# The third tile's x0 operands through DRAM, in a DLRM tower with a compressed interaction network on 8 cores

## The chip, the cores and the metric

One Trainium2 chip, one launch on 8 of its cores. Each core handles 64 of the 512 batch rows and no core waits for another. The metric is the device time in microseconds of the slowest core, as the median over executions.

## The reference

64 embedding tables are looked up (16 values each), three layers of pairwise products follow, and a small tower ends in one number per batch row:

```python
e = jnp.stack([tbl_f[ids[:, f]] for f in range(64)], axis=1)   # (512, 64, 16)
x_vec = e
for W, b in ((W0, b0), (W1, b1), (W2, b2)):                      # 128 channels each
    z = einsum('bhd,bfd->bhfd', x_vec, e).reshape(B, h * 64, 16)
    x_vec = einsum('oc,bcd->bod', W, z) + b[None, :, None]
    outs.append(x_vec.sum(axis=2))
h = concatenate([concatenate(outs, axis=1), dense_ctx], axis=1)  # 384 + 16
h = maximum(h @ W_top1 + b_top1, 0)
h = maximum(h @ W_top2 + b_top2, 0)
y = h @ W_top3
```

## The kernel before

**Tiles and batches.** The 64 rows of a core times the 16 embedding values are 1024 columns, cut into 8 tiles T of 128. Layer 1 works on six batches g of tiles (BATCHES, line 44): tiles 0, 1, 2 and 3 alone, then 4 and 5 together, then 6 and 7. Tile 2 is batch g=2.

**x0, two ways.** The embeddings come by 32 indirect DMAs on GpSimd's queue (`gather`, line 308), four for each tile, into emb. Layer 1 needs them twice: shifted by multiples of 8 fields (xs), and shifted by 0 to 3 fields (pair). For the batches below SELECTED = 3, TensorE makes both by multiplying emb with columns of a 0/1 matrix: `select_shifts` and `select_pairs` (lines 664 to 685), each four matrices times two halves of 64 rows. xs is copied from PSUM to SBUF by ScalarE and VectorE (`copy_shifts`, lines 449 and 564); the pairs stay in PSUM. For the other batches SP writes emb three times over into a DRAM scratch (`store_x0`, line 261) and reads it back with the shifts as addresses into xs and pair in SBUF (`load_x0`, line 273). SP does so batch by batch (line 291), behind the eight pieces of W1, and waits for the batch's gathers ahead of its store and for the store ahead of its load.

**Layer 1.** VectorE multiplies pair by xs into z: `form(g, m)`, line 423, four products of 128x512 for a batch of one tile. Line 435 is the form whose pair operand is in PSUM (g < SELECTED), line 445 the one with both operands in SBUF. TensorE multiplies z by W0 into acc, `layer1_unit(g, m)`, line 708. ScalarE and VectorE then split the result into a high and a low part, x1_hi (line 572) and x1_lo (line 459).

**Layer 2.** For each tile T, 16 quads q of four fields: `layer2_quad(T, q)` (line 734) is three matmuls of 128x512 (lines 744, 745 and 748), into one of five PSUM banks y in turn. Each quad is scaled by x0t and summed by the engine that OWNERS names (line 63): D for VectorE, which does it in four operations (`sum_quad`, line 465), A for ScalarE, whose products (`scale_quad`, line 581) GpSimd adds up (line 364). In T=1 the pattern is DADDADDADDADDADD. TensorE reuses a bank once its quad is taken. At the end of a tile GpSimd folds its own sum and VectorE's into x2t(T) (lines 374 to 382). VectorE's first quad of tile T waits for x2t(T-2) (line 471), since it reuses that sum's buffer.

**Layer 3** multiplies x2t(T) by block-diagonal x0 (`form_blocks` on GpSimd, line 324) in `gram_of(T)` on TensorE, line 750; the tower follows at the end.

**The order** is written out by hand, as tables that say ahead of which quad (T, q) an engine does what: UNIT_AT and FORM_AT (layer-1 units and their products), SHIFTS_AT and PAIRS_AT (selections), TURN_AT (`turn_x0`, line 687, which transposes x0 for x0t), GRAM_AT, and LATE_GATHERS, by which GpSimd issues one gather behind each addition of tile T and the rest of its share behind the last. Each engine goes through its program in order; a wait holds all that stands behind it on that engine.

Of the kernel before, what the change touches and what calls it, by code (L numbers as in the profile page):

```python
# [31 lines left out]
HALVES = 2  # L32
GATHERS = CORE_B // HALVES
# [12 lines left out]
Z_SLOTS = 4  # L46


SELECTED = 3
SKIP = BATCHES[SELECTED - 1][1] * P  # L50


# [16 lines left out]

HEAD_GATHERS = 6  # L70
W1_GPSIMD = {14: (4,), 16: (6,)}
LATE_GATHERS = {0: (16, 23), 1: (23, 28), 2: (28, GATHERS)}

# [15 lines left out]
TURN_AT = {(0, 13): 1, (1, 12): 2, (2, 6): 3, (3, 4): 4, (5, 0): 5}  # L89
SHIFTS_AT, PAIRS_AT = {(0, 1): 1, (1, 1): 2}, {(0, 3): 1, (1, 3): 2}  # L90
BLOCKS_AT = {0: (0, 1), 1: (2,), 2: (3,), 3: (4,), 5: (5,)}
GRAM_AT = {(2, 4): 0, (3, 4): 1, (4, 0): 2} | {(T + 1, 13): T for T in range(3, TILES - 2)}

# [16 lines left out]
def owned(engine, tile, quads=QUADS):  # L110

    return sum(o.count(engine) for o in OWNERS[:tile]) + OWNERS[tile][:quads].count(engine) if tile < TILES else \
        sum(o.count(engine) for o in OWNERS)


def adds_before(tile):

    return owned("A", tile, 0) + tile


def build(nc, ids, tables, dense, w0a, w0b, w0sq, w1, w2, bias, bias1, wt1, wt1d, bt1, wt2, bt2, wt3, sel, mask, fold, out):
    x0_scratch = nc.dram_tensor("x0_scratch", (SEL_W, ROWS), F32, kind="Internal").ap()

    with ExitStack() as ctx:
# [3 lines left out]
        def ps(name, shape):  # L128
            return ctx.enter_context(nc.psum_tensor(name, shape, F32))

        def sem(name):
            return ctx.enter_context(nc.semaphore(name))

        def sb_twice(name, other, shape):

            with nc.sbuf_tensor(other, shape, F32) as whole:
# [56 lines left out]
        y_ps = ps("y", [P, Y_BANKS, QUAD_COLS])  # L193
        y = [y_ps[:, n, :] for n in range(Y_BANKS)]
        acc = ps("acc", [P, QUAD_COLS])
        gram_banks = ps("gram_ps", [P, ROW_GROUPS, QUAD_COLS])
# [3 lines left out]

        half = P // HALVES
        xs_ps = [[banks[:, h, 0:UNIT * half].rearrange("p (k n) -> p k n", n=half) for h in range(HALVES)]
                 for banks in (y_ps, gram_banks, gram_banks)]
        pair_ps = [banks[:, :, 0:UNITS * half].rearrange("p h (m n) -> p h m n", n=half)
                   for banks in (y_ps[:, HALVES:2 * HALVES, :], gram_banks, gram_banks)]
        fill_ps = y[4]
        turned_ps = [gram_ps[1], gram_ps[0], gram_ps[0], acc, acc, acc]

# [14 lines left out]
        gathered = [sem(f"gathered_{g}") for g in range(len(BATCHES))]  # L223
        x0_stored, x0_loaded = ([None] * SELECTED + [sem(f"x0_{s}_{g}") for g in range(SELECTED, len(BATCHES))]
                                for s in ("stored", "loaded"))
# [20 lines left out]
        def _(sp):  # L246
# [10 lines left out]
            def load_w1(k):  # L257
                cols = slice(k * PIECE_COLS, (k + 1) * PIECE_COLS)
                sp.dma_start(w1_whole[:, cols], w1[:, cols]).then_inc(w1_in[k], 16)

            def store_x0(g):

                first, end = BATCHES[g]
                width = (end - first) * P
                sp.wait_ge(gathered[g], 16 * (end - first) * TILE_GATHERS)
                for h in range(HALVES):
                    src = emb[h * FIELDS:(h + 1) * FIELDS, first * HALF_TILE:end * HALF_TILE]
                    src = src.rearrange("p (r n) -> p r n", r=1)
                    dst = bass.AP(x0_scratch.tensor, first * P + h * width // 2,
                                  [[ROWS, FIELDS], [FIELDS * ROWS, REPEATS], [1, width // 2]])  # L270
                    sp.dma_start(dst, src.to_broadcast([FIELDS, REPEATS, width // 2])).then_inc(x0_stored[g], 16)
# [17 lines left out]
            for k in range(W1_PIECES):  # L289
                load_w1(k)  # L290
            for g in range(SELECTED, len(BATCHES)):
                store_x0(g)
# [14 lines left out]
        def _(pool):  # L307
# [42 lines left out]
            for T in range(TILES):  # L350
                par = T % 2
                first, step, mine = owned("A", T, 0), adds_before(T), OWNERS[T].count("A")
                next_gather, end_gather = LATE_GATHERS.get(T, (0, 0))

# [35 lines left out]
        def _(dve):  # L390
# [32 lines left out]
            def form(g, m):  # L423
# [4 lines left out]
                cols = slice(first * P, end * P)  # L428
                if g < SELECTED:
                    dve.wait_ge(xs_copied, HALVES * (g + 1))  # L430
# [115 lines left out]
        def _(act):  # L546
# [5 lines left out]
            def square(g):  # L552

                first, end = BATCHES[g]
                width = (end - first) * P
                if g < SELECTED:
                    act.wait_ge(xs_copied, HALVES * (g + 1))
# [6 lines left out]
            def copy_shifts(g):  # L564

                act.wait_ge(xs_selected, g + 1)
                act.activation(xs[:, :, g * P:g * P + half], xs_ps[g][0], ACT.Copy).then_inc(xs_copied, 1)
# [7 lines left out]
            def take_x0t(g):  # L575
                first, end = BATCHES[g]
                act.wait_ge(x0t_done, g + 1)
                act.activation(x0t[:, first:end, :].rearrange("p t f -> p (t f)"),
                               turned_ps[g][:, 0:(end - first) * FIELDS], ACT.Copy).then_inc(x0t_ready, 1)
# [39 lines left out]
            for T in range(TILES):  # L619

                act.wait_ge(x0t_ready, batch_of(T) + 1)
                for q in range(QUADS):
                    if (T, q) in SHIFTS_AT:
                        copy_shifts(SHIFTS_AT[T, q])
                    if (T, q) in TURN_AT:
                        take_x0t(TURN_AT[T, q])
                    if (T, q) in ROUND_AT:
# [28 lines left out]
        def _(pe):  # L656
# [20 lines left out]
            def select_pairs(g):  # L677

                if g > 0:
                    pe.wait_ge(xs_copied, HALVES * (g + 1))  # L680
                for m in range(UNITS):
                    if g == 0:
                        pe.wait_ge(pairs_laid, m + 1)
                    mm = select(g, [pair_ps[g][:, h, m, :] for h in range(HALVES)], sel_pair_sb[:, m, :])
                mm.then_inc(pair_selected, 1)

            def turn_x0(g):
                first, end = BATCHES[g]

                if g < SELECTED:  # L690
                    pe.wait_ge(xs_copied, HALVES * (g + 1))
                    if g > 0:
                        pe.wait_ge(formed, (g + 1) * UNITS)
                else:
                    pe.wait_ge(x0_loaded[g], 48)

                if g > 0 and turned_ps[g] is turned_ps[g - 1]:
                    pe.wait_ge(x0t_ready, g)
                if turned_ps[g] is acc:
                    pe.wait_ge(sum1_taken, g)  # L700

                for T in range(first, end):
                    n = T - first
                    mm = pe.matmul(turned_ps[g][:, n * FIELDS:(n + 1) * FIELDS], xs[0:FIELDS, 0, T * P:(T + 1) * P],  # L704
                                   sel_sb[0:FIELDS, FIELDS - PAIR_SHIFT:2 * FIELDS - PAIR_SHIFT], start=True, stop=True)
                mm.then_inc(x0t_done, 1)
# [95 lines left out]
            for T in range(TILES):  # L802
                for q in range(QUADS):
                    if (T, q) in SHIFTS_AT:
                        select_shifts(SHIFTS_AT[T, q])
                    if (T, q) in PAIRS_AT:
                        select_pairs(PAIRS_AT[T, q])
                    if (T, q) in TURN_AT:
                        turn_x0(TURN_AT[T, q])
                    if (T, q) in UNIT_AT:  # L810
# [117 lines left out]
```

## Time and profile before

| | |
|---|---|
| median of the runs | 176.52 us (175.61 to 199.81) |
| the profiled execution | 176.99 us |
| its span on the slowest core, core 5 | 175.2 us |
| spans of the other cores | 169.9 to 174.0 us |
| mean granted TensorE clock, core 5 | 0.971 (the others 0.980 to 1.000) |
| busy, core 5: TensorE, GpSimd, VectorE, ScalarE | 163.6, 128.3, 121.5, 86.4 us |
| tile 1's quads on TensorE, core 5 | about 47.3 to 65.3 us |

All times in a timeline are microseconds from the first instruction of the span. A timeline line gives the start, the duration, the engine, the source line, the operation, what it writes and reads, and, where the engine stood still ahead of it, for how long and what ended that.

### The profile page before, as it was taken

Reading aid. Unit: us, or ns where it says so; the run is one execution under the profiler, and the core shown is the slowest. Engines: PE = TensorE matmul, PEld = TensorE weight load, DVE = VectorE, ACT = ScalarE, POOL = GpSimd, SP = SyncE. Lnnn points to the kernel's source line nnn. Section 1 sums busy time; section 2 is a strip of 40 time slices with the busy share of each in tenths; the row PEclk is TensorE's granted clock in tenths of the full one; section 3 lists DMA queues with packets and bytes.
Section 4 is the critical chain, followed back from the end, with each engine's and each line's share of the span. In section 5 each row is a group of like instructions: output and inputs, shape, how many; then the busy total and the mean of one; then the engine's idle time right before and its main releaser. Section 6 shows DMA issues by size and latency. Waiting matters only on the chain.

```text
span 175.2 us, 3190 instructions; the slowest of 8 cores (169.9 to 175.2 us)
## 1 busy us (share of the span) xinstructions
PE 163.6 (93%) x1058; PEld 129.2 (74%) x1058; DVE 121.5 (69%) x360; ACT 86.4 (49%) x267; POOL 128.3 (73%) x114
## 2 busy tenths in 40 slices
PE   0997849999999999999999999999999999999995
PEld 0454627889788886788788878778887878878994
DVE  1145287379769879967998498699657987897111
ACT  2010167379633436554753468665346777752211
POOL 0854166827999999999999999899985998993000
PEclk9999995589999999999999999999999999999999
DMA  5847999102300001565001369800006930000000
GB/s 57 231 72 207 258 316 342 43 19 50 85 6 4 2 2 2 54 120 126 3 7 45 62 102 213 342 6 6 0 0 254 408 123 0 4 2 2 4 4 0
DMA packets 9314, 15.68 MB, mean 90 GB/s; under 512 B 2498, under 2 KB 7234, under 8 KB 9042
## 3 DMA queue, kind: packets, MB, share of 16 engines
q1 hardware_dynamic: 7698, 15.09, 29.4%
q0 software_dynamic: 1024, 0.26, 3.5%
q10 hardware_dynamic: 576, 0.13, 0.4%
q8 instruction: 8, 0.13, 0.3%
q14 instruction: 8, 0.07, 0.1%
HBM read 14.99 MB, written 0.49 MB: 88 GB/s over the span
## 4 chain that ended last, share of the span: by engine, by line
PE 84%; DMA 11%; DVE 1%; ACT 1%; issue 0%; SPq 0%
PE y L744 19%; PE y L748 18%; PE y L745 17%; PE acc L718 14%; DMA w_whole<-in_w 4%; DMA emb<-in_tables,rows 3%; PE gram_ps L661 3%; PE gram_ps L761 3%; DMA w_sb<-in_w0a 3%; PE y L776 2%; PE acc L776 2%; DMA ids_info<-in_ids 1%; PE gram_ps L850 1%; PE acc L723 1%; PE acc L704 1%; DVE w_lo L420 1%
## 5 line engine op out<-in xcount | busy, mean ns | idle before, releaser
L483 DVE SCALAR_TENSOR_TENSOR acc_v<-y,x0t,acc_v 128x128 f32<-128x128 f32 x264 | 73.1, 342 | 19.2 <-PE y L748 18.7
L593 ACT ACTIVATE prod<-y,x0t 128x128 f32<-128x128 f32 x216 | 61.9, 371 | 43.5 <-PE y L748 38.7
L744 PE MATMUL y<-w_hi,x_hi 128*128 128x512 f32 x128 | 55.9, 436 | 1.9 <-ACT x_hi L572 1.9
L364 POOL TENSOR_TENSOR acc_p<-acc_p,prod 128x512 f32<-128x512 f32 x38 | 51.8, 1363 | 5.7 <-ACT prod L593 2.2
L748 PE MATMUL y<-w_hi,x_lo 128*128 128x512 f32 x128 | 51.7, 404 | 0.5 <-DVE x_lo L459 0.5
L745 PE MATMUL y<-w_lo,x_hi 128*128 128x512 f32 x128 | 51.6, 403 | 0.0
L311 POOL DMA_INDIRECT emb<-in_tables,rows x32 | 34.7, 1085 | 18.7 <-DMA w_whole<-in_w 6.9
L718 PE MATMUL acc<-z,w_sb 128*128 128x128 f32 (+1 forms) x192 | 31.9, 311 | 2.1 <-DVE z L435 1.9
L718 PEld LDWEIGHTS acc<-z,w_sb 128*128 128x128 f32 x192 | 28.2, 190 | 6.7 <-DVE w_sb L415 2.4
L744 PEld LDWEIGHTS y<-w_hi,x_hi 128*128 128x128 f32 x128 | 24.9, 194 | 9.9 <-ACT x_hi L572 2.7
L748 PEld LDWEIGHTS y<-w_hi,x_lo 128*128 128x128 f32 x128 | 24.8, 193 | 6.8 <-DVE x_lo L459 1.0
L745 PEld LDWEIGHTS y<-w_lo,x_hi 128*128 128x128 f32 x128 | 24.9, 195 | 4.5
L445 DVE TENSOR_TENSOR z<-pair,xs 128x1024 f32<-128x1024 f32 (+1 forms) x12 | 15.7, 1307 | 0.0
L550 ACT ACTIVATE w_hi<-w_whole 128x1024 fp32r<-128x1024 f32 x8 | 8.6, 1077 | 9.8 <-DMA w_whole<-in_w 9.8
L767 PE MATMUL y<-sel_sb 128*128 128x512 f32 (+1 forms) x14 | 8.5, 737 | 4.8 <-DMA sel_sb<-in_sel 4.8
L601 ACT ACTIVATE gram<-gram_ps 128x260 f32<-128x260 f32 x15 | 8.6, 684 | 6.7 <-PE gram_ps L761 6.7
L420 DVE TENSOR_TENSOR w_lo<-w_whole,w_hi 128x1024 fp32r<-128x1024 f32 x6 | 7.5, 1243 | 5.1 <-ACT w_hi L550 5.1
L364 POOL TENSOR_TENSOR acc_p<-prod 128x512 f32<-128x512 f32 x8 | 10.3, 1284 | 0.5
L375 POOL TENSOR_TENSOR acc_p<-acc_p,acc_v 128x512 f32<-128x512 f32 x7 | 9.9, 1408 | 0.4 <-DVE acc_v L483 0.3
L767 PEld LDWEIGHTS y<-sel_sb 128*128 128x128 f32 x14 | 3.1, 249 | 7.5 <-DMA sel_sb<-in_sel 4.8
L319 POOL TENSOR_TENSOR w_lo<-w_whole,w_hi 128x1024 fp32r<-128x1024 f32 x2 | 4.8, 2396 | 4.4 <-ACT w_hi L550 4.3
L481 DVE TENSOR_SCALAR acc_v<-y,x0t 128x128 f32<-128x128 f32 x24 | 6.9, 341 | 0.0
(81 smaller groups left out, 114.1 us busy)
## 6 DMA issues: line engine op xcount, KB each, us to landing
w_whole<-in_w SPq DMA_DIRECT2D x8, 512.0 KB, 10.4
w_early<-in_w SPq DMA_DIRECT2D x1, 2048.0 KB, 16.8
z<-in_w SPq DMA_DIRECT2D x1, 2048.0 KB, 8.4
w_sb<-in_w0a SPq DMA_DIRECT2D x2, 512.0 KB, 5.6
gram<-in_w0b SPq DMA_DIRECT2D x2, 512.0 KB, 6.7
xs<-x_scratch SPq DMA_DIRECT2D x2, 512.0 KB, 6.9
pair<-x_scratch SPq DMA_DIRECT2D x4, 256.0 KB, 9.2
xs<-in_wt SPq DMA_DIRECT2D x1, 768.0 KB, 9.9
```

What stands on the lines that cost most here:

```text
L311: pool.indirect_dma_start(out=emb[:, n * EMBED:(n + 1) * EMBED], out_offset=None, in_=tables, in_offset=bass.IndirectOffsetOnAxis(ap=rows[ ...
L364: pool.tensor_tensor(acc_p[:], sum_of, prod[:, (first + a) % PRODS], ALU.add).then_inc(added, 1)
L375: pool.tensor_tensor(acc_p[:], acc_p[:], acc_v[:, par], ALU.add).then_inc(added, 1)
L420: dve.tensor_tensor(w1_lo[:, cols], w1_whole[:, cols], w1_hi[:, cols].bitcast(F32), ALU.subtract).then_inc(w1_split[k], 1)
L445: dve.tensor_tensor(z[:, n % Z_SLOTS, :, 0:width], operand.rearrange("p (k n) -> p k n", k=1).to_broadcast([P, UNIT, width]), xs[:, :, col ...
L483: op = dve.scalar_tensor_tensor(acc_v[:, par, k, :], y_f, x0t[:, T, f:f + 1], bias1_rows[:, :] if first else acc_v[:, par, k, :], ALU.mult ...
L593: op = act.activation(prod[:, mine % PRODS, k, :], y[n % Y_BANKS][:, k * HID:(k + 1) * HID], ACT.Copy, scale=x0t[:, T, f:f + 1])
L718: mm = pe.matmul(acc[:, 0:width], w0_sb[:, m * UNIT + k, :], z[:, n % Z_SLOTS, k, 0:width], start=m == 0 and k == 0, stop=False)
L744: pe.matmul(bank[:, :], x1_hi[:, cols], w1_hi[:, w], start=True, stop=False)
L745: pe.matmul(bank[:, :], x1_hi[:, cols], w1_lo[:, w], start=False, stop=False)
L748: pe.matmul(bank[:, :], x1_lo[:, cols], w1_hi[:, w], start=False, stop=True).then_inc(y_done, 1)
L767: pe.matmul(fill_ps[:, 0:times * P], sel_sb[:, 0:P], sel_sb[:, 0:P].rearrange("p (r n) -> p r n", r=1).to_broadcast([P, times, P]), start= ...
```

## The change

SELECTED falls from 3 to 2: g=2 takes its x0 operands through the DRAM scratch, as g=3, 4 and 5 do, so its selections, its two copies of xs and the PSUM views for them go, its products read SBUF alone, and pair grows by one tile's columns. `turn_x0(2)` moves from ahead of quad (1, 12) to ahead of quad (1, 6). The 24th gather (number 23) moves from behind the first addition of T=1 to behind the last gather of T=0, ahead of `form_blocks` and the fold of tile 0.

```diff
--- before.py
+++ after.py
@@ -46,7 +46,7 @@
 Z_SLOTS = 4
 
 
-SELECTED = 3
+SELECTED = 2
 SKIP = BATCHES[SELECTED - 1][1] * P
 
 
@@ -69,7 +69,7 @@
 
 HEAD_GATHERS = 6
 W1_GPSIMD = {14: (4,), 16: (6,)}
-LATE_GATHERS = {0: (16, 23), 1: (23, 28), 2: (28, GATHERS)}
+LATE_GATHERS = {0: (16, 24), 1: (24, 28), 2: (28, GATHERS)}
 
 
 
@@ -86,8 +86,8 @@
            (2, 4): (3, 0), (2, 6): (3, 1), (2, 8): (3, 2), (2, 10): (3, 3),
            (3, 3): (4, 0), (3, 5): (4, 1), (3, 7): (4, 2), (3, 9): (4, 3),
            (4, 15): (5, 0), (5, 1): (5, 1), (5, 3): (5, 2), (5, 6): (5, 3)}
-TURN_AT = {(0, 13): 1, (1, 12): 2, (2, 6): 3, (3, 4): 4, (5, 0): 5}
-SHIFTS_AT, PAIRS_AT = {(0, 1): 1, (1, 1): 2}, {(0, 3): 1, (1, 3): 2}
+TURN_AT = {(0, 13): 1, (1, 6): 2, (2, 6): 3, (3, 4): 4, (5, 0): 5}
+SHIFTS_AT, PAIRS_AT = {(0, 1): 1}, {(0, 3): 1}
 BLOCKS_AT = {0: (0, 1), 1: (2,), 2: (3,), 3: (4,), 5: (5,)}
 GRAM_AT = {(2, 4): 0, (3, 4): 1, (4, 0): 2} | {(T + 1, 13): T for T in range(3, TILES - 2)}
 
@@ -200,9 +200,9 @@
 
         half = P // HALVES
         xs_ps = [[banks[:, h, 0:UNIT * half].rearrange("p (k n) -> p k n", n=half) for h in range(HALVES)]
-                 for banks in (y_ps, gram_banks, gram_banks)]
+                 for banks in (y_ps, gram_banks)]
         pair_ps = [banks[:, :, 0:UNITS * half].rearrange("p h (m n) -> p h m n", n=half)
-                   for banks in (y_ps[:, HALVES:2 * HALVES, :], gram_banks, gram_banks)]
+                   for banks in (y_ps[:, HALVES:2 * HALVES, :], gram_banks)]
         fill_ps = y[4]
         turned_ps = [gram_ps[1], gram_ps[0], gram_ps[0], acc, acc, acc]
```

## Rows read from the trace of the kernel before

**Rows 1.** The page's busy time by engine: us (share of the span) x instructions.

```profile
PE 163.6 (93%) x1058; PEld 129.2 (74%) x1058; DVE 121.5 (69%) x360; ACT 86.4 (49%) x267; POOL 128.3 (73%) x114
```

**Rows 2.** The page's chain that ended last, by engine.

```profile
PE 84%; DMA 11%; DVE 1%; ACT 1%; issue 0%; SPq 0%
```

**Rows 3.** Timeline of TensorE on core 5: start us, us, what.

```profile
47.52 0.39 PE L745 MATMUL y<-w_lo,x_hi 128*128 128x512 f32 x1
...
49.44 0.39 PE L745 MATMUL y<-w_lo,x_hi 128*128 128x512 f32 x1
...
50.13 0.39 PE L745 MATMUL y<-w_lo,x_hi 128*128 128x512 f32 x1
...
54.61 1.11 PE L718 MATMUL acc<-z,w_sb 128*128 128x128 f32 x8
...
55.79 0.39 PE L745 MATMUL y<-w_lo,x_hi 128*128 128x512 f32 x1
...
60.34 0.39 PE L745 MATMUL y<-w_lo,x_hi 128*128 128x512 f32 x1
...
61.60 0.40 PE L745 MATMUL y<-w_lo,x_hi 128*128 128x512 f32 x1
...
68.16 0.71 PE L761 MATMUL gram_ps<-blocks,x2t 64*128 64x260 f32 x4
```

**Rows 4.** Timeline of GpSimd on core 5.

```profile
26.35 1.16 POOL L311 DMA_INDIRECT emb<-in_tables,rows  x1 [0.78 <-DMA w_whole<-in_w]
...
51.13 1.29 POOL L364 TENSOR_TENSOR acc_p<-acc_p,prod 128x512 f32<-128x512 f32 x1
...
59.89 0.95 POOL L311 DMA_INDIRECT emb<-in_tables,rows  x1 [0.16 <-issue]
60.86 1.20 POOL L329 TENSOR_TENSOR blocks<-x0t,mask_sb 128x256 f32<-128x256 f32 x2
...
64.17 0.46 POOL L382 TENSOR_TENSOR x2t<-acc_p 128x128 f32<-128x128 f32 x1
...
66.15 0.98 POOL L311 DMA_INDIRECT emb<-in_tables,rows  x1 [0.16 <-POOL acc_p L364]
```

**Rows 5.** Timeline of SP's queue on core 5.

```profile
70.29 1.32 SPq L271 DMA_DIRECT2D x_scratch<-emb  x2
74.58 0.38 SPq L278 DMA_DIRECT2D xs<-x_scratch  x1
```

**Rows 6.** DMA issues by form: KB each, median us to landing.

```profile
xs<-x_scratch SPq DMA_DIRECT2D x1, 256.0 KB, 5.1
```

**Rows 7.** Line 435 on core 5: ns min/median/max, first and last start us.

```profile
L435 DVE TENSOR_TENSOR z<-gram_ps,xs x8: 676/680/692, 32.1 to 59.8; 128x512 f32<-128x512 f32 x8
```

**Rows 8.** Timeline of VectorE on core 0, T=2.

```profile
65.61 0.68 DVE L445 TENSOR_TENSOR z<-pair,xs 128x512 f32<-128x512 f32 x1
...
67.53 1.47 DVE L445 TENSOR_TENSOR z<-pair,xs 128x512 f32<-128x512 f32 x1
...
69.96 1.75 DVE L445 TENSOR_TENSOR z<-pair,xs 128x512 f32<-128x512 f32 x1
```

**Rows 9.** Timeline of GpSimd on core 0, the same stretch.

```profile
65.58 1.55 POOL L311 DMA_INDIRECT emb<-in_tables,rows  x1 [0.16 <-POOL acc_p L364]
67.14 1.31 POOL L364 TENSOR_TENSOR acc_p<-acc_p,prod 128x512 f32<-128x512 f32 x1
68.60 1.23 POOL L311 DMA_INDIRECT emb<-in_tables,rows  x1 [0.16 <-POOL acc_p L364]
69.85 1.31 POOL L364 TENSOR_TENSOR acc_p<-acc_p,prod 128x512 f32<-128x512 f32 x1
```

**Rows 10.** Timeline of VectorE on core 5.

```profile
47.49 1.13 DVE L483 SCALAR_TENSOR_TENSOR acc_v<-y,x0t,acc_v 128x128 f32<-128x128 f32 x4 [0.27 <-PE y L748]
48.53 0.34 DVE L483 SCALAR_TENSOR_TENSOR acc_v<-y,x0t,bias_rows 128x128 f32<-128x128 f32 x1
...
66.86 0.34 DVE L483 SCALAR_TENSOR_TENSOR acc_v<-y,x0t,bias_rows 128x128 f32<-128x128 f32 x1
```

## The prediction, made before the change was run

> **What bounds the kernel now.** Three views, in this order. The page's table of busy time first: TensorE is busy for 93% of the span, GpSimd for 73%, VectorE for 69% [rows 1]. Then the chain that ended last, by engine: 84% of it is PE [rows 2], so what counts is how many microseconds of TensorE's queue the change takes away, and whether TensorE then has to wait where it does not wait now. Last the timelines of T=1, the stretch in which the third tile (g=2) is prepared. On TensorE the instructions follow one another there with no gap: a quad's L745 comes 0.69 us after the one before it (49.44 and 50.13) [rows 3]. VectorE and GpSimd are close behind, and the products `form(2, m)`, the gathers and the fold of x2t(0) all lie in T=1. All rows are of core 5, the slowest core, unless another is named.
>
> **1. TensorE's selections go.** Around `select_shifts(2)` the two L745 are at 47.52 and 49.44, so 1.92 us where an ordinary quad takes 0.69: 1.23 us [rows 3]. That is more than the 16 pieces' own time, because the first quad behind them also starts more slowly. `select_pairs(2)` shows the same pattern once more. The change takes 2 x 1.23 = 2.45 us off a queue that has no idle time. `turn_x0(2)` only moves, from (1, 12) to (1, 6): in either place it costs 60.34 to 61.60, 1.26 - 0.69 = 0.57 us [rows 3], so nothing in sum; but the first layer-1 unit of g=2, behind quad (1, 6), comes 0.57 later than it otherwise would. The two copies of xs (one on ScalarE, one on VectorE) go too; I count them at nothing beyond what the walk below uses.
>
> **2. The operands come through DRAM.** SP now stores g=2 first, behind the eight W1 pieces. The twelfth gather, the last that g=2 needs, is issued at 26.35 [rows 4]. From the 24th gather's issue at 66.15 [rows 4] to the store that waits for it, at 70.29, are 4.1 us, from that store to its load (74.58) 4.3 us [rows 5], and a 256 KB load lands in 5.1 us [rows 6]. So the data is there at about 26.4 + 4.1 + 4.3 + 5.1 = 40 us. The first product needs it at about 51.7 (below): 11 us of cover. The store of g=3 is queued behind this on SP, a few microseconds later than before; its products are a tile away. Cost: 0. Without the cover, each microsecond of lateness would hold VectorE's whole queue, and TensorE's with it.
>
> **3. The products change their source.** Before, `form(2, m)` reads one operand from PSUM (gram_ps) and one from SBUF; afterwards both come from SBUF. The eight products from gram_ps took 676 to 692 ns, whatever GpSimd did beside them [rows 7]. Products of the same shape with both operands in SBUF are seen for g=3. On core 0 one starts at 67.53, inside GpSimd's addition of 67.14 to 68.45, and takes 1.47; the next starts at 69.96, inside the addition that began at 69.85, and takes 1.75 [rows 8, 9]. Each ends some 0.55 us after the addition does: it has waited for GpSimd. The gather behind such an addition takes 1.23 [rows 9] where an undisturbed one takes 0.95 [rows 4]: GpSimd loses 0.27. Started together with a gather (65.61 and 65.58), the product is not slowed, but that gather takes 1.55, a loss of 0.6.
> The Trainium skill, page SBUF — State Buffer, section Who interferes with whom, says that a VectorE instruction with two SBUF inputs contends with a GpSimd instruction that reads SBUF, whichever starts second being blocked until the other is through, and that one with a single SBUF input does not. The trace agrees (0.68 always against 1.47 and 1.75). Without that rule step 3 would cost nothing and the gain would be the first rival's; with it, it is the walk's.
>
> The walk through T=1 on core 5. VectorE begins T=1 at 48.53 [rows 10]. A quad's four sums take 1.04 us (from 47.49 to 48.53, the next quad's start [rows 10]). Quads 0, 2 and 3 are its own, with no copy between any more, and y is there in time: `form(2, 0)` at 48.53 + 3 x 1.04 = 51.65. GpSimd's addition from 51.13 to 52.42 [rows 4] is running: the product ends at about 52.42 + 0.55 = 53.0. TensorE would want it at 54.61 [rows 3] - 2.45 + 0.57 = 52.73, so it waits 0.3. Then, as on core 0, the cycles lock: GpSimd's gather of 1.23 and its next addition begin about 1.4 after the previous addition's end, VectorE's next product (one quad in between) about 1.5 after it. So `form(2, 1)` and `form(2, 2)` run into the next additions (53.8 to 55.1 and 56.5 to 57.8) and end at about 55.7 and 58.4; `form(2, 3)`, two quads on (58.4 + 2.08 = 60.4, an addition's last tenth, then 0.6), ends at about 61.1. TensorE wants unit m at 52.73, then 2.33 later each time (two quads and a unit: 2 x 0.69, and 0.95 for the unit, since from its start at 54.61 to the next L745 at 55.79 are 1.18 [rows 3], where a quad alone needs a third of 0.69): 52.73, 55.06, 57.39, 59.72. Its wait is not four separate ones but the largest lag, 61.1 - 59.7 = 1.4 us.
>
> **4. The 24th gather ahead of the fold.** GpSimd does it behind the 23rd (59.89 to 60.84), where blocks now start at 60.86 [rows 4]; it takes 0.16 + 0.95 = 1.11. With the 4 x 0.27 of step 3, x2t(0) is done at 64.17 + 0.46 + 1.11 + 1.08 = 66.8 instead of 64.6 [rows 4]. Two wait for it. TensorE's `gram_of(0)`, at 68.16 [rows 3], would come at 68.16 - 2.45 + 1.4 = 67.1: just not late. VectorE's first sum of tile 2 (66.86 [rows 10]) comes at about 65.7 (61.1, four quads of 1.04 and some 0.5 for x1_lo) and waits some 1.1 us; the five banks of y cover that, since TensorE wants that bank five quads later, at about 68.5, and has it at 68.0. T=1 then has one gather less, so from there GpSimd is where it was. What it buys: g=4's store, which waits for this gather (66.15 to 70.29), comes some 4 us earlier, so g=4's operands do not become the next thing late. Bounds of the step: no gain, since TensorE waits for no gather in T=1 to T=3 today, and a loss of 0.3 us if this gather too takes 1.55, 0.6 longer, where gram_of(0) has 0.3 to spare.
>
> **Sum.** -2.45 + 1.4 = -1.05 us. The profiled execution took 176.99 (span 175.2 and 1.8 around it), so 175.9; the median of the runs, 176.52, lies 0.47 lower, so I predict 175.5 us. The bounds of steps 3 and 4 together: no contention at all leaves x2t(0) at 65.7, and the gain is 2.3 to 2.45; the highest prices (second rival) lose 1.2.
>
> **Rivals.** *Full gain.* The products miss GpSimd's additions, or win against them. For it: two of core 0's four products of g=3 took an ordinary time or lay beside a gather. Against it: the first product's start comes half a microsecond inside an addition on core 5, and from there the cycles have nearly the same length. gram_of(0) at 65.71 then waits 0.1 for x2t(0): 174.2 us. Chance 0.22.
> *Slower: GpSimd becomes the bound at gram_of(0).* Each product costs GpSimd not 0.27 but 0.6 (the gather of 1.55) to 0.9 (a whole product, 0.68, and the 0.27). It decides from 68.16 - 64.63 = 3.53 us of delay of x2t(0), so from 3.53 - 1.11 = 2.4, 0.6 for each of four. At 0.9 each x2t(0) comes at 69.3, 1.2 us after gram_of(0) ran before, and TensorE stands still until then: 177.7 us. Against it: only one of core 0's products cost as much as 0.6. Chance 0.14.
> *The operands are late.* The store and the load stand in one queue behind W1 and beside the gathers; if the data came at 55 instead of 40, VectorE would stand 3.4 us in T=1, TensorE about 3.5 + 1.4: 179 us. The 11 us of cover speak against it. Chance 0.04.
> *The change does not do what it says for the time:* g=4 or g=5 is late after all, or the cores' spans (169.9 to 175.2, set before T=1) move by more than the effect. About 176.5. Chance 0.10. My forecast keeps 0.50.
>
> **How the numbers follow.** The forecast alone reaches from 174.8 to 176.3. The range takes in the full gain and the slower case with some tenths for the runs' own spread (175.61 to 176.52): 173.6 to 177.7. Two per cent is 3.5 us, about what a measurement of this kernel can tell from no change. The selections are worth 2.45 at most, so faster than 173.0 needs a gain that no step shows: 0.04. Slower than 180.0 needs the late operands or several of the losses at once: 0.04. Within 2%: 0.92.
>
> **What would show it.** Right: no selections in T=1; `form(2, m)` on the line of the products from SBUF, two or more of them at 1.3 to 1.8 us; TensorE waiting some tenths ahead of each unit of g=2, 1 to 1.5 us in all; x2t(0) later by about 2 us against T=1's start; VectorE waiting for it at (2, 0); SP's load of g=2 landed by about 40. Wrong: all four products at 0.68 and TensorE without a gap (the full gain); TensorE idle ahead of gram_of(0) for over 1 us (the slower case); VectorE idle ahead of `form(2, 0)` for a DMA (late operands).

## The result and the profile after

The changed kernel takes 178.31 us (median; 177.07 to 179.98). Against the kernel before, run beside it on the same chips, the ratio is 1.0107, 95% interval 1.0079 to 1.0135: about 1.9 us slower, where 175.5 us and a gain of 1.05 were forecast, and outside the range that was given. (The medians, 178.31 and 177.82 over 42 runs each, lie only 0.5 us apart, because they hold disturbed runs, more of them of before, which the ratio leaves out; the size of the loss is therefore surer from the tile lengths below than from the times.)

First the page of the profile after: busy time, the chain that ended last, and the products of layer 1. Its slowest core is core 1, span 175.4 us, time 177.15.

```profile
PE 160.7 (92%) x1026; PEld 125.0 (71%) x1026; DVE 127.8 (73%) x359; ACT 85.9 (49%) x266; POOL 129.1 (74%) x114
...
PE 68%; DVE 9%; issue 9%; DMA 7%; POOL 3%; SPq 1%; ACT 1%
...
L445 DVE TENSOR_TENSOR z<-pair,xs 128x512 f32<-128x512 f32 (+1 forms) x16 | 26.2, 1637 | 0.0
```

TensorE is busy 2.9 us less than before [rows 1] and the kernel is slower. The chain says where to look: PE's share fell from 84% [rows 2] to 68%, and VectorE with "issue" now holds 18% of it. VectorE is busy 6.3 us more.

Next, how long TensorE takes for each tile, from its first L744 of a tile to the first of the next. This is the sharpest view of this case: the cores of one profile that wait for no DMA mostly agree within some hundredths, while tile 0, ahead of T=1, varies from 18.4 to 23.5 us from core to core of before and blurs the whole time.

| us | T=1 | T=2 | T=3 | T=4 | T=5 | sum |
|---|---|---|---|---|---|---|
| before, core 5 | 17.98 | 16.70 | 20.44 | 12.77 | 19.40 | 87.29 |
| after, core 1 | 17.19 | 18.90 | 20.45 | 12.77 | 19.40 | 88.71 |
| difference | -0.79 | +2.20 | 0 | 0 | 0 | +1.42 |

On all eight cores T=1 became shorter (17.2 to 17.5), and on all eight T=2, in which no instruction of TensorE was changed, became 2.2 us longer. (T=3 took 21.5 on two cores of before and 20.5 on the other six and on all after.) The rest of the 1.9 us lies within the interval of the runs. So most of the forecast gain is there, and T=2 gives back more than all of it. The timeline of TensorE shows where:

```profile
46.01 0.39 PE L744 MATMUL y<-w_hi,x_hi 128*128 128x512 f32 x1
...
51.87 1.13 PE L718 MATMUL acc<-z,w_sb 128*128 128x128 f32 x8 [0.25 <-issue]
...
57.19 1.16 PE L718 MATMUL acc<-z,w_sb 128*128 128x128 f32 x8 [0.15 <-DVE z L445]
...
63.20 0.39 PE L744 MATMUL y<-w_hi,x_hi 128*128 128x512 f32 x1
...
66.08 0.71 PE L761 MATMUL gram_ps<-blocks,x2t 64*128 64x260 f32 x4
...
70.19 1.13 PE L718 MATMUL acc<-z,w_sb 128*128 128x128 f32 x8 [0.56 <-DVE z L445]
...
72.81 1.16 PE L718 MATMUL acc<-z,w_sb 128*128 128x128 f32 x8
...
78.78 1.16 PE L718 MATMUL acc<-z,w_sb 128*128 128x128 f32 x8 [0.73 <-DVE z L445]
```

`gram_of(0)` (L761) has no wait. The layer-1 units of g=3 have: the first stands 0.56 us for its product. From the first unit to the last it takes 78.78 - 70.19 = 8.59 us; on core 5 of before the same units start at 71.86 and 78.76, 6.90 apart, in a tile that starts at 65.27:

```profile
65.27 0.40 PE L744 MATMUL y<-w_hi,x_hi 128*128 128x512 f32 x1
...
71.86 1.13 PE L718 MATMUL acc<-z,w_sb 128*128 128x128 f32 x8
...
78.76 1.05 PE L718 MATMUL acc<-z,w_sb 128*128 128x128 f32 x8
```

That is 1.69 us for the spacing of the four, and 0.40 of them being later against the tile's start (70.19 - 63.20 = 6.99, before 71.86 - 65.27 = 6.59): 2.1 of the 2.2. The products that they wait for, in the timeline of VectorE:

```profile
47.25 0.34 DVE L483 SCALAR_TENSOR_TENSOR acc_v<-y,x0t,bias_rows 128x128 f32<-128x128 f32 x1
...
50.37 1.35 DVE L445 TENSOR_TENSOR z<-pair,xs 128x512 f32<-128x512 f32 x1
...
52.68 1.75 DVE L445 TENSOR_TENSOR z<-pair,xs 128x512 f32<-128x512 f32 x1
...
55.38 1.75 DVE L445 TENSOR_TENSOR z<-pair,xs 128x512 f32<-128x512 f32 x1
...
59.12 0.72 DVE L445 TENSOR_TENSOR z<-pair,xs 128x512 f32<-128x512 f32 x1
...
65.78 0.35 DVE L483 SCALAR_TENSOR_TENSOR acc_v<-y,x0t,bias_rows 128x128 f32<-128x128 f32 x1 [0.91 <-issue]
...
67.86 2.19 DVE L445 TENSOR_TENSOR z<-pair,xs 128x512 f32<-128x512 f32 x1
...
71.01 1.75 DVE L445 TENSOR_TENSOR z<-pair,xs 128x512 f32<-128x512 f32 x1
...
73.71 1.74 DVE L445 TENSOR_TENSOR z<-pair,xs 128x512 f32<-128x512 f32 x1
...
76.42 2.31 DVE L445 TENSOR_TENSOR z<-pair,xs 128x512 f32<-128x512 f32 x1
```

and GpSimd beside it:

```profile
60.94 0.94 POOL L311 DMA_INDIRECT emb<-in_tables,rows  x1 [0.27 <-issue]
61.90 1.19 POOL L329 TENSOR_TENSOR blocks<-x0t,mask_sb 128x256 f32<-128x256 f32 x2
...
65.23 0.46 POOL L382 TENSOR_TENSOR x2t<-acc_p 128x128 f32<-128x128 f32 x1
...
67.20 0.98 POOL L311 DMA_INDIRECT emb<-in_tables,rows  x1 [0.15 <-POOL acc_p L364]
68.20 1.29 POOL L364 TENSOR_TENSOR acc_p<-acc_p,prod 128x512 f32<-128x512 f32 x1
```

The first sum of tile 2, at 65.78, stood idle for 0.91 us. The profile names no releaser ("issue"), but the program has one: line 471 waits for x2t(0), which is done at 65.23 + 0.46 = 65.69. Behind that sum and one more quad stands `form(3, 0)`, which starts at 67.86, inside the gather of 67.20 to 68.18; it then takes 2.19 us, until 0.56 after the end of the next addition (69.49). From there the products and the additions alternate, 2.70 us for each round (71.01, 73.71, 76.42); the fourth product is done at 78.73, and the last unit, which waits for it, starts at 78.78. So the reading to be tested, which the expectations call theory A: the moved gather and the slower products of T=1 make x2t(0) late; VectorE waits for it at the head of tile 2; it enters its products too late and out of step, and TensorE waits for them. The chain of waits of the same stretch (start, us, what) tells it in this order:

```profile
61.90 1.19 POOL blocks L329 x2
...
64.61 0.26 DVE acc_v L483
64.87 0.91 issue
65.78 0.35 DVE acc_v L483
...
67.86 0.15 DVE z L445
68.01 1.96 issue
...
72.81 1.16 PE acc L718 x8
```

Both "issue" pieces are VectorE: the wait for x2t(0), and the product at 67.86 that stands inside the 2.19 us of its own row.

### The profile page after: what moved, and what is told of

The parts are those of the page before. It is cut to its first block, busy times and chain, and to the rows that moved or that the text cites. A ratio compares the mean times of both kernels' runs of the same rounds, so it can differ in the third digit from the quotient of the medians.

```text
span 175.4 us, 3128 instructions; the slowest of 8 cores (172.2 to 175.4 us)
## 1 busy us (share of the span) xinstructions
PE 160.7 (92%) x1026; PEld 125.0 (71%) x1026; DVE 127.8 (73%) x359; ACT 85.9 (49%) x266; POOL 129.1 (74%) x114
## 4 chain that ended last, share of the span: by engine, by line
PE 68%; DVE 9%; issue 9%; DMA 7%; POOL 3%; SPq 1%; ACT 1%
PE y L744 15%; PE y L748 14%; PE y L745 14%; PE acc L718 11%; DVE acc_v L483 4%; DMA w_whole<-in_w 4%; DVE z L445 4%; DMA w_sb<-in_w0a 3%; PE gram_ps L761 3%; PE y L776 2%; PE acc L776 2%; PE gram_ps L661 2%; POOL emb L311 1%; PE gram_ps L850 1%; PE acc L723 1%
## 5 line engine op out<-in xcount | busy, mean ns | idle before, releaser
L483 DVE SCALAR_TENSOR_TENSOR acc_v<-y,x0t,acc_v 128x128 f32<-128x128 f32 x264 | 72.8, 342 | 12.9 <-PE y L748 12.7
L744 PE MATMUL y<-w_hi,x_hi 128*128 128x512 f32 x128 | 54.8, 428 | 1.7 <-ACT x_hi L572 1.7
L745 PE MATMUL y<-w_lo,x_hi 128*128 128x512 f32 x128 | 51.0, 398 | 0.0
L311 POOL DMA_INDIRECT emb<-in_tables,rows x32 | 35.4, 1106 | 20.3 <-DMA w_whole<-in_w 6.7
L718 PE MATMUL acc<-z,w_sb 128*128 128x128 f32 (+1 forms) x192 | 32.6, 314 | 4.8 <-DVE z L435 2.6
L718 PEld LDWEIGHTS acc<-z,w_sb 128*128 128x128 f32 x192 | 27.7, 190 | 11.7 <-DVE z L445 4.0
L744 PEld LDWEIGHTS y<-w_hi,x_hi 128*128 128x128 f32 x128 | 24.4, 190 | 9.5 <-ACT x_hi L572 2.6
L745 PEld LDWEIGHTS y<-w_lo,x_hi 128*128 128x128 f32 x128 | 24.4, 191 | 4.5
L445 DVE TENSOR_TENSOR z<-pair,xs 128x512 f32<-128x512 f32 (+1 forms) x16 | 26.2, 1637 | 0.0
L415 DVE TENSOR_TENSOR w_sb<-w_sb,gram 128x1024 f32<-128x1024 f32 x2 | 2.5, 1232 | 7.4 <-issue 4.6
## 6 DMA issues: line engine op xcount, KB each, us to landing
w_early<-in_w SPq DMA_DIRECT2D x1, 2048.0 KB, 18.4
pair<-x_scratch SPq DMA_DIRECT2D x4, 256.0 KB, 12.5
```

Of the source, the lines that this page charges most:

```text
L311: pool.indirect_dma_start(out=emb[:, n * EMBED:(n + 1) * EMBED], out_offset=None, in_=tables, in_offset=bass.IndirectOffsetOnAxis(ap=rows[ ...
L445: dve.tensor_tensor(z[:, n % Z_SLOTS, :, 0:width], operand.rearrange("p (k n) -> p k n", k=1).to_broadcast([P, UNIT, width]), xs[:, :, col ...
L483: op = dve.scalar_tensor_tensor(acc_v[:, par, k, :], y_f, x0t[:, T, f:f + 1], bias1_rows[:, :] if first else acc_v[:, par, k, :], ALU.mult ...
L718: mm = pe.matmul(acc[:, 0:width], w0_sb[:, m * UNIT + k, :], z[:, n % Z_SLOTS, k, 0:width], start=m == 0 and k == 0, stop=False)
L744: pe.matmul(bank[:, :], x1_hi[:, cols], w1_hi[:, w], start=True, stop=False)
L745: pe.matmul(bank[:, :], x1_hi[:, cols], w1_lo[:, w], start=False, stop=False)
```

## The experiments

Lengths of tiles are of core 1, in the order T=1 to T=5, unless others are named. Ratios are to the kernel before.

### First round: which part costs, and by what way

**e1: the gather put back.** The change without its second half.

```diff
-LATE_GATHERS = {0: (16, 24), 1: (24, 28), 2: (28, GATHERS)}
+LATE_GATHERS = {0: (16, 23), 1: (23, 28), 2: (28, GATHERS)}
```

> The changed kernel with the 24th gather back behind the first addition of T=1. Tile lengths are taken on TensorE, from the first L744 of a tile to that of the next: before T=1 17.99 and T=2 16.70 us, changed 17.20 and 18.90. Theory A (VectorE's first quad of tile 2 waits for x2t(0), enters T=2 late, and from there every product of g=3 starts inside an addition of GpSimd): x2t(0) is 1.2 us earlier, VectorE waits for it no more, T=1 17.2, T=2 16.7 to 17.5, the kernel 1.2 to 2 us faster than the changed one if g=4's operands still come in time. Rival B (any GpSimd addition beside the products locks them, whoever is late): T=2 stays at 18.5 or more. Rival C (the gather's place matters because of g=4's operands): T=3 longer than 20.45 by over 0.5.

Measured: ratio 1.0053 (0.9981 to 1.0125). T=1 17.48, T=2 16.70: the loss of T=2 is gone with the move undone, as theory A wants. But cores 2, 3 and 5 have T=3 of 26.5, 28.0 and 23.7, and core 6 21.3. On core 3 (VectorE, then TensorE):

```profile
86.86 2.19 DVE L445 TENSOR_TENSOR z<-pair,xs 128x1024 f32<-128x1024 f32 x1 [3.82 <-DMA pair<-x_scratch]
```
```profile
86.88 0.90 PE L704 MATMUL acc<-sel_sb,xs 64*128 64x64 f32 x3 [4.62 <-DMA pair<-x_scratch]
```

VectorE waited 3.82 us and TensorE 4.62 for g=4's operands. With the gather at its old place these come too late: SP stores g=4 behind the 24th gather, and this kernel has no slack for it on those cores. (How late differs from core to core, and the runs reach from 177.77 to 182.14 us; the profiled one took 181.91.) So rival C holds beside theory A: the move of the gather buys what step 4 says that it buys, and it cannot simply be dropped. The other five cores lose in T=4 (13.4 to 14.2 for 12.77), which the third run explains.

**e2: the gather alone.** The kernel before with only LATE_GATHERS changed.

> The kernel before with only the 24th gather moved ahead of the fold of tile 0. Theory A: x2t(0) is 1.1 us later, still 1 us ahead of VectorE's first quad of tile 2, so T=1 18.0 and T=2 16.7 to 16.8, the time that of before within 0.3 us. Rival D (the gather's move alone costs what was lost): T=2 over 18, the time 1.5 us or more above before.

Measured: ratio 0.9965 (0.9903 to 1.0028), no difference that shows. 17.99, 17.03, 20.47, 12.77, 19.39: T=2 is 0.3 to 0.6 us longer on the eight cores, not 2.2 (theory A had expected at most 0.1). Its products of g=3 lock as well:

```profile
68.99 1.34 DVE L445 TENSOR_TENSOR z<-pair,xs 128x512 f32<-128x512 f32 x1
...
71.29 1.74 DVE L445 TENSOR_TENSOR z<-pair,xs 128x512 f32<-128x512 f32 x1
...
73.99 1.74 DVE L445 TENSOR_TENSOR z<-pair,xs 128x512 f32<-128x512 f32 x1
...
76.69 2.31 DVE L445 TENSOR_TENSOR z<-pair,xs 128x512 f32<-128x512 f32 x1
```

Three of four are as slow as after, and TensorE's units still start at 71.92, 74.28, 76.56 and 79.05; only the last is later than a unit of before would be, by 0.2. Slow products by themselves thus cost at most 0.3 to 0.6 us, not 2.2. The rest takes a VectorE that is already late.

**e3: a third buffer for VectorE's sum.** The changed kernel; acc_v gets three buffers, so the first quad of tile T waits for x2t(T-3).

```diff
-        acc_v = sb("acc_v", [P, 2, QUAD, HID])
+        acc_v = sb("acc_v", [P, 3, QUAD, HID])
...
-                par, n = T % 2, T * QUADS + q
+                par, n = T % 3, T * QUADS + q
...
-                if first and T >= 2:
-                    dve.wait_ge(x2t_ready, T - 1)
+                if first and T >= 3:
+                    dve.wait_ge(x2t_ready, T - 2)
```

> The changed kernel with a third buffer for VectorE's sums (acc_v), so that its first quad of tile 2 no longer waits for x2t(0); nothing else moves, x2t(0) itself is as late as in the changed kernel. Theory A: VectorE enters T=2 about 0.9 us earlier; T=1 17.2, T=2 16.7 to 17.6 (gram_of(0) is ready at about its turn), the kernel 1.2 to 2 us faster than the changed one. Rival B: T=2 18.5 or more and no change of the time.

Measured: ratio 0.9969 (0.9918 to 1.0021). 17.20, **16.69**, 20.45, **14.06**, 19.42. VectorE:

```profile
61.87 0.34 DVE L483 SCALAR_TENSOR_TENSOR acc_v<-y,x0t,bias_rows 128x128 f32<-128x128 f32 x1
...
63.94 0.74 DVE L445 TENSOR_TENSOR z<-pair,xs 128x512 f32<-128x512 f32 x1
...
65.85 1.56 DVE L445 TENSOR_TENSOR z<-pair,xs 128x512 f32<-128x512 f32 x1
...
68.37 1.76 DVE L445 TENSOR_TENSOR z<-pair,xs 128x512 f32<-128x512 f32 x1
...
71.09 1.74 DVE L445 TENSOR_TENSOR z<-pair,xs 128x512 f32<-128x512 f32 x1
```

The wait is gone and T=2 has its old length, on all eight cores, although three of the four products still lock. This is the run that shows theory A: the same gather and the same products, x2t(0) as late as after (19.69 us behind the start of T=1; after: 19.68), and without the wait nothing is lost in T=2.

What counts is when the last of the four products is done. In before the last unit starts 78.76 - 65.27 = 13.5 us into the tile. The fourth product is done 12.5 us into it in e3, 12.7 in e1, 13.7 in e2 and 15.5 after the change (76.42 + 2.31 - 63.20), and T=2 is longer by 0, 0, 0.3 and 2.2 us. From e2 to the changed kernel these are 1.9 us: 1.0 because the first product starts later (4.66 us into the tile for 3.65), behind the wait, and 0.85 because, starting there, it takes 2.19 for 1.34.

Part of the gain is lost again two tiles on, on TensorE:

```profile
107.98 0.71 PE L761 MATMUL gram_ps<-blocks,x2t 64*128 64x260 f32 x4 [1.22 <-POOL x2t L382]
```

`gram_of(3)`, ahead of quad (4, 13), now comes before GpSimd has x2t(3). TensorE runs some 2 us earlier there than after, and GpSimd has not become faster by as much. After the change this place was covered by T=2's own loss (L761 at 111.81 with no wait, x2t(3) done at 111.01).

**e4: g=2's products with a PSUM operand.** The changed kernel, where `form(2, m)` takes its pair operand from PSUM; the values there are the second tile's. `turn_x0(2)` is back at (1, 12), behind the last of these products.

```diff
+                if g == SELECTED:
+                    operand = pair_ps[g - 1][:, :, m, :]
...
-TURN_AT = {(0, 13): 1, (1, 6): 2, (2, 6): 3, (3, 4): 4, (5, 0): 5}
+TURN_AT = {(0, 13): 1, (1, 12): 2, (2, 6): 3, (3, 4): 4, (5, 0): 5}
```

> The changed kernel with the products of g=2 reading their pair operand from PSUM (the second tile's pairs, which still stand there, so the third tile's products take the wrong pairs), and turn_x0(2) back ahead of quad (1, 12). Loads, stores and gathers as in the changed kernel. If the products' second SBUF operand is what costs T=1: all four products at 0.68 us, T=1 15.5 to 15.8 instead of 17.2. x2t(0) then is done about 1.1 us earlier than in the changed kernel but TensorE 1.5 us earlier. Theory A: VectorE still waits 1.2 to 1.5 us for x2t(0) ahead of T=2, so T=2 stays long, 18 to 19.5. Rival B without the wait: T=2 near 18.9 too; the one that B cannot have is T=2 under 17.5.

Measured: 176.6 us. T=1 is 16.47 on five cores and 15.87 on three; T=2 18.76 to 19.17. On core 1 (its lines are numbered 9 to 11 higher than after's):

```profile
48.94 0.68 DVE L449 TENSOR_TENSOR z<-gram_ps,xs 128x512 f32<-128x512 f32 x1
...
62.93 0.35 DVE L492 SCALAR_TENSOR_TENSOR acc_v<-y,x0t,bias_rows 128x128 f32<-128x128 f32 x1 [0.80 <-issue]
...
65.00 2.18 DVE L454 TENSOR_TENSOR z<-pair,xs 128x512 f32<-128x512 f32 x1
```

With one operand in PSUM g=2's products take 0.68 again, and T=1 gains 0.7 to 1.3 us more; so step 3's price was real. (15.5 to 15.8 was expected; on core 1 TensorE stands 0.74 us ahead of the first unit, for a product that itself took 0.68.) T=2 loses the same 2.1 to 2.5 us, with a wait for x2t(0) of the same kind (0.77 to 1.20 on the eight cores, after 0.91 to 0.94) and the same product of 2.18 behind it. The slow products of T=1 alone are not what makes tile 2 late: without them x2t(0) is done 0.8 to 1.1 us earlier against the start of T=1, but TensorE and VectorE reach tile 2 earlier by about as much.

### Second round: is what lies behind of the same kind?

**e5** is e3 with `gram_of(3)` moved from (4, 13) to (5, 2). **e8** gives the kernel before the same slack (third buffer, `gram_of(3)` at (5, 2), `gram_of(0)` at (2, 12)), to see if the slack alone is worth anything.

```diff
-GRAM_AT = {(2, 4): 0, (3, 4): 1, (4, 0): 2} | {(T + 1, 13): T for T in range(3, TILES - 2)}
+GRAM_AT = {(2, 4): 0, (3, 4): 1, (4, 0): 2, (5, 2): 3} | {(T + 1, 13): T for T in range(4, TILES - 2)}
```

> As e3_third_sum_buffer, and gram_of(3) moved from ahead of quad (4, 13) to ahead of (5, 2). In e3 T=4 took 14.1 us instead of 12.77, with TensorE standing 1.2 us ahead of gram_of(3) for x2t(3). If GpSimd's chain of additions, gathers and folds (late by its losses to the products) is the next bound and only there: T=4 goes to 12.1 to 12.3 (gram_of(3) leaves it) and T=5 to 19.9 to 20.0 (it enters there), together 1.3 us less than in e3, and the kernel is 0.6 to 1.0 us faster than before. If TensorE is held by something else in T=4 as well (a bank of y not yet taken), T=4 and T=5 together stay above 33.0.

> The kernel before (selections on TensorE, gathers as before) with the third buffer for VectorE's sums, gram_of(0) ahead of (2, 12) and gram_of(3) ahead of (5, 2): the moves of e5 to e7 without the change itself. If those moves only give cover that the changed kernel lacks, nothing is waiting in the kernel before and every tile stays as it was: T=1 18.0, T=2 16.7, T=3 20.45, T=4 plus T=5 32.17, the time that of before within 0.3 us. If they save time by themselves, T=1 to T=5 falls below 87.0 (before 87.3).

Measured: e5 0.9934 (0.9881 to 0.9987); 17.33, 16.70, 20.45, 11.94, 20.23, sum 86.65. T=4 and T=5 together are 32.17, as before: TensorE waits for x2t(3) no more, and T=1's gain of 0.65 stays to the end. e8 1.0008 (0.995 to 1.0066), sum 87.56: without the change this slack buys nothing. So the change is worth about 0.6 us of TensorE's time where two waits are given room, and costs 1.4 where they are not.

**e6** moves g=2's products two quads ahead (to (1, 2), (1, 4), (1, 6), (1, 8)) in e5, so that TensorE never waits for them, and `gram_of(0)` to (2, 12). **e7** moves g=3's too, to (2, 1), (2, 3), (2, 6), (2, 8); **e9** g=4's as well, to (3, 1), (3, 3), (3, 5), (3, 7).

> As e5_gram3_later, with the four products of g=2 two quads earlier on VectorE (ahead of quads 2, 4, 6 and 8 of T=1) and gram_of(0) moved from ahead of (2, 4) to ahead of (2, 12). If TensorE's 1.4 us in T=1 are the products' lateness alone and not their waiting as such: T=1 15.6 to 16.2, T=2 16.7 to 17.0 (no gap ahead of its units), and the kernel 1.8 to 2.4 us faster than before. If VectorE, with 3 us of waits for GpSimd in T=1, is itself the bound, T=1 stays at 16.8 to 17.2 and TensorE waits for banks of y instead of z.

> As e6_products_earlier, with the four products of g=3 earlier too (ahead of quads 1, 3, 6 and 8 of T=2 in place of 4, 6, 8 and 10). In e6 T=1 was 15.46 us and T=2 18.05, with TensorE waiting ahead of the units of g=3 and VectorE never idle. If what is lost in T=2 is again the products' lateness: T=2 16.7 to 17.2, T=3 20.45 to 20.8, T=1 to T=3 together about 53 (before 55.13, changed 56.56), the kernel 1.5 to 2.5 us faster than before. If VectorE's total work over T=1 and T=2 is the bound, T=1 + T=2 stays near 33.5 as in e5 (33.93) and e6 (33.5), and TensorE waits for banks of y.

> As e7_both_earlier, with the four products of g=4 two quads earlier as well (ahead of quads 1, 3, 5 and 7 of T=3). In e7 T=1 to T=3 took 15.46, 17.0 and 21.8 us, and TensorE waited 0.9 us ahead of the first unit of g=4. If the loss is only handed on from one tile's products to the next's, it now falls away or goes on into T=3's later units: T=3 20.5 to 20.8 with T=1 and T=2 as in e7, T=1 to T=5 together 85.0 to 85.5 (before 87.3), the kernel 2 us faster than before, ratio about 0.988. If VectorE and GpSimd in their waiting for each other bound the stretch from T=1 to T=3, T=3 stays at 21.5 or more and the ratio at 0.993.

| us | T=1 | T=2 | T=3 | T=4 | T=5 | sum | ratio to before (95%) |
|---|---|---|---|---|---|---|---|
| e5 | 17.33 | 16.70 | 20.45 | 11.94 | 20.23 | 86.65 | 0.9934 (0.9881 to 0.9987) |
| e6 | 15.46 | 18.32 | 20.68 | 11.98 | 20.26 | 86.70 | 0.9984 (0.9924 to 1.0045) |
| e7 | 15.46 | 17.03 | 21.82 | 11.94 | 20.23 | 86.48 | 0.9930 (0.9883 to 0.9977) |
| e9 | 15.47 | 17.03 | 20.99 | 11.94 | 20.23 | 85.66 | 1.0006 (0.9960 to 1.0051) |

e6 missed: T=1 has the whole gain of the selections (17.98 - 15.46 = 2.52), and T=2 gives 1.6 of the 1.87 that T=1 gained against e5 back (on the other seven cores it is 18.0 to 18.1, so 1.3 to 1.4), because g=3's products now come late against the earlier TensorE. e7 repairs T=2 but misses too: the loss moves to T=3 (21.8, expected 20.45 to 20.8), where TensorE waits for g=4's first product:

```profile
79.37 1.97 PE L718 MATMUL acc<-z,w_sb 128*128 128x256 f32 x8 [0.86 <-DVE z L445]
```

e9 repairs most of that, and has the lowest sum yet on six cores, but not the time (1.0006, expected about 0.988): on cores 3 and 6 TensorE now reaches g=5's `turn_x0` ahead of its data (core 3: 1.30 us, last section), and T=4 and T=5 there are 13.4 and 21.8; the slowest core sets the time. These runs show why a loss wandered: TensorE was kept back by its selections to about the pace of VectorE, GpSimd and the DMAs, and every place with less slack than the gain takes its part of it.

**e10: the last batch later.** e9, with the work that waits for g=5's data put back by two or three quads:

```diff
-TURN_AT = {(0, 13): 1, (1, 6): 2, (2, 6): 3, (3, 4): 4, (5, 0): 5}
+TURN_AT = {(0, 13): 1, (1, 6): 2, (2, 6): 3, (3, 4): 4, (5, 3): 5}
...
-           (4, 15): (5, 0), (5, 1): (5, 1), (5, 3): (5, 2), (5, 6): (5, 3)}
+           (5, 2): (5, 0), (5, 4): (5, 1), (5, 6): (5, 2), (5, 8): (5, 3)}
```

The units of g=5 go to (5, 5), (5, 7), (5, 9), (5, 12), `gram_of(2)` to (4, 3) and `gram_of(3)` to (5, 1).

> As e9_three_earlier, with the work of g=5 later in T=5 (turn_x0(5) ahead of quad 3 in place of 0, its products ahead of quads 2, 4, 6 and 8 of T=5, its units ahead of 5, 7, 9 and 12) and gram_of(2) ahead of (4, 3). In e9 six cores took 85.7 us from T=1 to the end of T=5, but cores 3 and 6 stood 1.3 us ahead of turn_x0(5) for g=5's load and took 88.6, the granted clock falling to 0.92 behind that. If the load is late by only that much, all cores now take 85 to 86.5 (before 87.3, changed 88.7) and the kernel is 1 to 2 us faster than before, ratio 0.988 to 0.995. If more of g=5's load is late, TensorE waits for it in T=5 again and two or more cores stay above 87.

Measured: 174.38 us (173.75 to 175.88), ratio 0.9827 (0.9770 to 0.9883). 15.47, 17.25, 19.72, 12.02, 20.91; the sums of the eight cores lie between 85.1 and 85.4, as expected, and no core's TensorE shows a wait from T=1 to the end of T=5. The page's chain:

```profile
PE 83%; DMA 12%; DVE 1%; ACT 1%; issue 0%; SPq 0%
```

TensorE holds the chain again as it did before [rows 2], and takes 2 us less from T=1 to T=5. This version beats both kernels: by the ratio it is 2.1 to 4.1 us faster than before, more than expected, and the tiles explain some 2 of them. The kernel before was not run with all of e10's moves, only with those of e8. But on core 5 of before TensorE shows no wait from 25.1 to 172.9 us, so there is none that such moves could take away.

## Why the prediction was wrong

**Step 1, the selections (-2.45): right.** With g=2's products in time, T=1 is 15.46 (e6), 2.52 less than before.

**Step 2, the operands through DRAM (0): right.** SP issues g=2's loads from 36.25 on core 1, and they take 5.7 to 6.5 us to land, so the data is there at about 44 instead of 40; the first product starts at 50.37 and waits for no DMA.

**Step 3, the products against GpSimd (+1.4): right in mechanism and nearly in size.** Walked out were products of some 1.3, 1.7, 1.7 and 0.7 us; the rows have 1.35, 1.75, 1.75 and 0.72. TensorE's waits and slips in T=1 come to 17.19 - 15.46 = 1.7 us. The Trainium skill, page SBUF — State Buffer, section Who interferes with whom, has it that a VectorE instruction with two SBUF inputs and a GpSimd instruction that reads SBUF hold each other off; the trace agrees: 1.35 to 1.75 from SBUF well inside an addition, 0.68 with the PSUM operand of e4. What it makes of the time is e4's T=1, 0.7 to 1.3 us shorter.

**Step 4, the gather ahead of the fold (0): wrong, and this is the step that failed.** Its numbers were good: against T=1's start, x2t(0) is done at 65.69 - 46.01 = 19.68, before at 64.63 - 47.29 = 17.34, so 2.3 later where 2.2 was forecast, and VectorE waits 0.91 where 1.1 was. What failed is the sentence "the five banks of y cover that". They cover the sums that stand behind the wait: TensorE does not stop for a bank. But VectorE's queue holds the products of g=3 too, two quads on, and no bank of y covers those; they started 1.0 us later, and the first, now starting inside a gather, took 2.19 us. The walk followed one consumer of the waiting queue, the nearest, and not the next. It was also against the sense of step 3, which had shown that the moment at which a product begins decides whether it takes 0.7 or 1.75 us. Instead of 0, the step, on top of step 3's delay, cost 2.2.

Further on the step has it that from there "GpSimd is where it was". That failed too, two tiles later. It left out step 3's own 4 x 0.27 us, which GpSimd does not get back: in e3 x2t(3) is done 64.8 us behind the start of T=1, before 63.4. And TensorE was to be 1 us ahead, while `gram_of(3)` had only about that much slack: on core 5 of before x2t(3) was done at 110.71 and L761 started at 111.67. In e3, with T=2 repaired, it waits 1.22 us.

**The sum.** -0.79 in T=1 instead of -1.05, and +2.20 in T=2 instead of 0: +1.42 on TensorE, against 1.9 plus or minus 0.5 measured.

**The rivals.** The slower case came nearest, since a late x2t(0) is where the loss starts. But its condition did not come: it needed x2t(0) some 3.5 us late, by products that cost GpSimd 0.6 to 0.9 each, and x2t(0) was 2.3 late, as the forecast itself had it, with gathers that lost 0.3 each. And it looked at the wrong one of the two consumers: `gram_of(0)` was just in time (x2t(0) at 65.69, L761 at 66.08). That a loss came, and of about its size, is no success of its reasoning. "Full gain" falls with T=1 at 17.19. "Operands late" did not come for g=2, but e1 shows it for g=4, where the gather is not moved, and e9 for g=5.

## What to carry to other kernels

When a change makes an in-order engine wait, look at everything that stands behind the wait on that queue until the slack is used up, not only the next instruction: here the sums were covered by buffers and the products, two quads further on, were not. When work is taken from the bounding engine, every wait of that engine comes nearer by the gain; list the slack of each (here 1.0 us at `gram_of(3)`) before the gain is counted, and expect to move those places along with it. And when a tuned order loses by a change that is right in itself, the length of each stage on the bounding engine, core by core, shows in one table where it is given back.

## What was not expected of the hardware

**A two-SBUF product that begins inside a gather** was held for longer than one that begins inside an addition. Before, a product that began 0.03 us after a gather took 0.68 and the gather was stretched [rows 8, 9]. After, the one at 67.86 began 0.66 into the gather and ended only 0.56 after the end of the addition that followed it: 2.19 us. The next two are held by one addition each, 1.75. It is not the gather alone: the fourth, at 76.42, began 0.11 into the multiplication of `form_blocks` (76.31 to 76.93), ended 0.57 after the end of the addition behind it (78.16), and took 2.31. Why such a product loses to two instructions in a row was not tried.

**The granted clock fell behind a stall of little more than a microsecond.** In e9, core 3, TensorE:

```profile
111.69 0.66 PE L704 MATMUL acc<-sel_sb,xs 64*128 64x64 f32 x4 [1.30 <-DMA pair<-x_scratch]
```

and three stretches of the same core (length; busy time of PE, PEld, DVE, ACT, POOL with counts; granted clock; DMA share; GB/s):

```profile
107.00:111.00 4.00, 3.39 (x15) 2.40 (x13) 3.31 (x12) 2.66 (x10) 3.76 (x5) 1.00 0.85 208
...
113.00:117.00 4.00, 4.00 (x13) 2.32 (x12) 3.52 (x9) 2.26 (x6) 3.71 (x3) 0.57 0.47 171
...
118.00:130.00 12.00, 12.00 (x56) 10.21 (x55) 7.78 (x19) 4.67 (x18) 11.11 (x9) 1.00 0.01 1
```

The stall itself was 1.30 us and stands in T=4 (13.35 for 11.94 on core 1). Behind it the granted clock was 0.57, so mostly at the lower of its two levels (1.2 GHz, of 2.4), for some 4 us in which TensorE was busy throughout, and T=5 took 21.77 where core 1, with no stall, took 20.23. So the wait cost more than twice its own length. Core 6 shows the same (1.35 us of stall; 13.36 and 21.79), and on core 3 of e1, behind the 4.62 us, the granted clock was 0.50 from 88 to 92 us. What sets when the clock falls was not tried.
